# Three graph layers woven batch by batch, transposed adjacency read from memory, 12 batches' states held in SBUF for the scan

### What is the reference?

```python
def layer0(x, adj):      # W1 256x1024, W2 1024x256
    agg = epsilon * x + adj @ x
    h = silu(rmsnorm(agg @ W1 + b1) * rms_weight)
    return h @ W2 + b2
def layer1(x, adj):
    a = adj + eye; d = a.sum(-1) ** -0.5
    return relu((d[:, None] * a * d[None, :]) @ x @ W.T + b)
def layer2(x, adj):
    return relu(x @ weight[:256] + (adj @ x) @ weight[256:] + bias)
def layer3(h_e, adj):    # a scan over the 512 nodes, all 32 graphs at once
    norm_adjT = adj.T / adj.sum(-1)[:, None]   # 0 where the sum is 0
    for i in range(512):
        x_par = norm_adjT[i] @ h           # h: states so far, h_e where not yet updated
        r, z = sigmoid(split(h_e[i] @ W_ioux.T + b_ioux + x_par @ W_iouh.T + b_iouh))
        hc = tanh(h_e[i] @ W_coux.T + b_coux + (x_par * r) @ W_couh.T + b_couh)
        h[i] = z * x_par + (1 - z) * hc
    return h
for layer in (layer0, layer1, layer2, layer3):
    x = layernorm(x + layer(x, adj))
```

### What was edited?

The layers' loop is unrolled over single batches. Step i of the new program does layer 0 of batch i, layers 1 and 2 of batch i-1 and the transposes of the finished features of batch i-2, interleaved on every engine in the orders below. The transposed adjacency is a further input, made on the host, and is loaded beside the plain one, which only the row sums still read; the 16 transposes a batch and their evictions are gone. Hidden products use the two G banks too, and VectorE adds and clips the four tiles of layers 1 and 2 at once. The first 12 batches' results are written into `held`, an SBUF tensor that outlives the layers, and stay there as the scan's states; x3 is neither stored nor loaded for them. In the scan SyncE's queue begins with the first block's columns, TensorE's first products no longer wait for the weights, and the other 20 states are all issued at the start. The node-by-node part of the scan is as before apart from the place of those 12 states.

The diff, cut (removed lines of `graph_layers` and its unchanged helpers are left out):

```diff
+        def x3_at(b):
+            return held[:, b] if b < HELD else xa[b % 3]
+        def stages(i):
+            return i < NB, 0 <= i - 1 < NB, 0 <= i - 2 < NB
+        t_at = {}
...
+            def load_adjT(b):
+                sp.dma_start(adjT[b % 2][:], adjT_in[b]).then_inc(ld_adjT[b % 2], 16)
+            def load_x(b):
+                sp.dma_start(x_in[b % 2][:], x[b].rearrange("(t p) d -> p t d", p=P)).then_inc(ld_x[b % 2], 16)
+            def load_adj(b):
+                sp.dma_start(adj_in[:], adj[b].rearrange("(t p) m -> p t m", p=P)).then_inc(ld_adj, 16)
+            def store(b):
+                if b >= HELD:
+                    sp.wait_ge(x_done[2], b + 1)
+                    sp.dma_start(x3[b].rearrange("(t p) d -> p t d", p=P), xa[b % 3][:]).then_inc(out_x[b % 3], 16)
...
+            for i in range(NB + 2):
+                first, later, last = stages(i)
+                if last:
+                    store(i - 2)
+                if i + 1 < NB:
+                    sp.wait_ge(rs_done, i + 1)
+                    load_adj(i + 1)
+                if i + 2 < NB:
+                    sp.wait_ge(g_full[0], 2 * i + 2)
+                    sp.wait_ge(res_done, i + 1)
+                    load_x(i + 2)
+                if later and i + 1 < NB:
+                    sp.wait_ge(g_full[2], 2 * (i - 1) + 2)
+                    load_adjT(i + 1)
+                if i == NB:
+                    sp.wait_ge(rsT_done, 5)
...
-                    pe.wait_ge(t_evac, it * TG + g + 1)
-                def adj_transposes(s):
-                    pe.wait_ge(ld_adj[s], 16 * it + 16)
-                    for c in range(NT):
-                        group_free(TADJ[s] + c)
-                        bank = T[c % 2]
-                        for t in range(NT):
-                            last = nc.tensor.transpose(bank[:, t * P:t * P + P], adj_in[s][:, t, c * P:c * P + P],
...
+            for i in range(NB + 2):
+                first, later, last = stages(i)
+                if first:
+                    aggregate0(i)
+                if last:
+                    pe.wait_ge(x_done[2], i - 1)
+                    features(("x3", i - 2), x3_at(i - 2))
+                if later:
+                    aggregate1(i - 1)
+                if first:
+                    hidden(i, 0)
+                if later:
+                    out1(i - 1)
+                if first:
+                    hidden(i, 1)
+                    hidden_transposes(i, 0)
+                    hidden(i, 2)
+                    out0(i, 0)
+                    hidden_transposes(i, 1)
+                if later:
+                    pe.wait_ge(x_done[1], i)
+                    features(("x2", i - 1), xa[(i - 1) % 3])
+                    aggregate2(i - 1)
+                if first:
+                    hidden_transposes(i, 2)
+                    out0(i, 1)
+                    hidden(i, 3)
+                if later:
+                    out2(i - 1)
+                if first:
+                    hidden_transposes(i, 3)
+                    out0(i, 2)
+                    out0(i, 3)
+                if i == NB:
+                    pe.wait_ge(rs_done, NB)
...
+            for i in range(NB + 2):
+                first, later, last = stages(i)
+                if first:
+                    evac_g(0, i, agg[0])
+                if last:
+                    if i - 2 >= 2:
+                        act.wait_ge(out_T[i % 2], 64 * ((i - 2) // 2))
                     for c in range(DC):
+                        evac_t(("x3", i - 2), c, x3Tb[i % 2][:, c, :])
+                if later:
+                    evac_g(1, i - 1, agg[1])
+                if first:
+                    square(i, 0)
+                    silu(i, 0)
+                    square(i, 1)
+                    square(i, 2)
+                    silu(i, 1)
+                if later:
                     for c in range(DC):
...
+            for i in range(NB + 1):
+                first, later, _ = stages(i)
+                if later:
+                    norm(0, i - 1)
+                if first:
+                    diag_one(i)
+                    degree(i)
+                if later:
+                    diag_plain(i - 1)
+                if first:
+                    rms(i, 0)
+                    rms(i, 1)
+                if later:
+                    norm(1, i - 1)
+                if first:
+                    rms(i, 2)
+                    rms(i, 3)
+                if i + 1 < NB:
+                    diag_eps(i + 1)
+                if later:
+                    norm(2, i - 1)
...
+            for i in range(NB + 2):
+                first, later, last = stages(i)
+                c = i - 1
+                if later:
+                    add_out0(c, 3)
+                if last:
+                    normalize(2, i - 2)
+                if later:
+                    normalize(0, c)
+                if first:
+                    row_sums(i)
+                    residual0(i)
+                    hidden(i, 0)
+                if later:
+                    for t in range(NT):
+                        take_out(1, c, t)
+                if first:
+                    rms_scale(i, 0)
+                if later:
+                    add_relu(1, c)
+                if first:
+                    hidden(i, 1)
+                if later:
                     settle()
+                    statistics(1, c, range(NT))
+                if first:
+                    hidden(i, 2)
+                    rms_scale(i, 1)
+                if later:
+                    normalize(1, c)
+                if first:
+                    rms_scale(i, 2)
+                    add_out0(i, 0)
+                    add_out0(i, 1)
+                    hidden(i, 3)
+                if later:
+                    take_out(2, c, 0)
+                    take_out(2, c, 1)
+                if first:
+                    rms_scale(i, 3)
+                if later:
+                    take_out(2, c, 2)
+                    take_out(2, c, 3)
+                    add_relu(2, c)
                     settle()
+                    statistics(2, c, range(NT))
+                if first:
+                    add_out0(i, 2)
...
         @block.sync
         def _(sp):
+            def columns(blk, g):
+                if g >= 2:
+                    sp.wait_ge(blk_full, blk * NO + g - 1)
+                if g == 2:
+                    sp.dma_start(feats0, x3T0[blk]).then_inc(feats_ld, 16)
+                sp.dma_start(cols[g % 2], adj_cols[blk, g]).then_inc(cols_ld[g % 2], 16)
+            columns(0, 0)
+            columns(0, 1)
+            sp.dma_start(pairs[0][0:NU, :], adj_pairs).then_inc(raw_ld, 16)
+            sp.dma_start(dv[0][0:NU], dinv).then_inc(raw_ld, 16)
             for dst, src in ((wx_iou, Wx_iou), (wh_iou, Wh_iou), (wx_co, Wx_co), (wh_co, Wh_co)):
                 sp.dma_start(dst[:], src.rearrange("(c p) n -> p c n", p=P)).then_inc(w_ld, 16)
             with nc.allow_non_contiguous_dma(reason="biases, a few hundred elements"):
                 for dst, a, b in ((bias, b_ioux, b_coux), (bias2, b_iouh, b_couh)):
                     sp.dma_start(dst[:, 0:4], a.rearrange("(c p) -> p c", p=P)).then_inc(w_ld, 16)
                     sp.dma_start(dst[:, 4:6], b.rearrange("(c p) -> p c", p=P)).then_inc(w_ld, 16)
-            sp.dma_start(pairs[0][0:NU, :], adj_pairs).then_inc(raw_ld, 16)
-            sp.dma_start(dv[0][0:NU], dinv).then_inc(raw_ld, 16)
+            columns(0, 2)
+            columns(0, 3)
             sp.wait_ge(pairs_scaled, SUB - 1)
             sp.dma_start(pairs_dv, pairs[0][0:NU, :]).then_inc(pairs_st, 16)
+            sp.dma_start(feats[:], x3T[0]).then_inc(feats_ld, 16)
+            for g in range(4, NO):
+                columns(0, g)
             sp.wait_ge(pairs_st, 16)
             def sub_loads(u):
...
         @block.tensor
         def _(pe):
-            pe.wait_ge(w_ld, 16 * 8)
-            pe.wait_ge(setup, 5)
             pe.sem_inc(own_done, 1)
             def strips(o, lhsT, rhs, start, stop):
...
                 last.then_inc(blk_full, 1)
             for g in range(NO):
-                pe.wait_ge(st_ld[g], 16 * OB)
+                if g * OB >= HELD:
+                    pe.wait_ge(st_ld[g], 16 * OB)
                 products(0, g)
+            pe.wait_ge(w_ld, 16 * 8)
+            pe.wait_ge(setup, 5)
             def superblock(it, final):
                 def own(hf, s, piece):
...
...
         def _(act):
             def load_states(g):
                 for b in range(OB):
-                    act.dma_start(state[:, g * OB + b, :, :],
+                    act.dma_start(states(g * OB + b, 1)[:, 0],
                                   x3[g * OB + b].rearrange("(t p) d -> p t d", p=P)).then_inc(st_ld[g], 16)
-            for g in range(3):
+            for g in range(HELD // OB, NO):
                 load_states(g)
             act.sem_inc(blk_evac, 2)
```

(199 more changed lines are left out.)

543 lines of the change are left out of this document (158 added, 385 removed).

### What does the profiler show before the change?

How to read it: one execution, slowest core, us unless ns; L and a number is a source line. 1 busy time by engine, 2 the same in 40 slices (tenths; PEclk the granted TensorE clock), 3 DMA queues, 4 the chain that set the end, 5 groups by cost and what they waited for, 6 DMA issues and landing times. The chain is left out here.

```text
span 4693.3 us, 117480 instructions
## 1 busy us (share of the span) xinstructions
PE 4176.4 (89%) x45025; PEld 3052.9 (65%) x45025; DVE 2336.4 (50%) x8878; ACT 1635.7 (35%) x4667; POOL 1493.6 (32%) x3044
## 2 busy tenths in 40 slices
PE   7989999899889998899875989899898989989896
PEld 4556565556556555556554777777777777777775
DVE  3444444544444444444441555555555555555555
ACT  2221222222222222122211554454545445454555
POOL 1111111111111111111111555545454554545455
PEclk9999999999999999999997999999999999999998
DMA  2111111101110111111116121121203012120211
GB/s 84 30 40 36 36 31 31 45 27 31 31 45 31 40 31 31 37 35 31 31 33 212 31 77 33 40 76 40 75 25 91 25 60 56 41 75 25 85 30 25
DMA packets 270842, 222.18 MB, mean 47 GB/s; under 512 B 170256, under 2 KB 230352, under 8 KB 269392
## 3 DMA queue, kind: packets, MB, share of 16 engines
q1 hardware_dynamic: 248400, 182.69, 13.3%
q0 software_dynamic: 5120, 16.78, 1.5%
q10 hardware_dynamic: 16896, 16.78, 1.1%
HBM read 165.58 MB, written 50.63 MB: 46 GB/s over the span
## 5 line engine op out<-in xcount | busy, mean ns | idle before, releaser
L239 PE MATMUL O<-w,hT 128*128 128x256 f32 x2048 | 466.1, 381 | 25.9 <-ACT hT L333 25.9
L239 PEld LDWEIGHTS O<-w,hT 128*128 128x128 f32 x2048 | 386.5, 190 | 125.6 <-issue 77.3
L222 PE MATMUL HP<-w,agg 128*128 128x512 f32 x1024 | 456.9, 594 | 12.1 <-ACT agg L338 12.1
L519 DVE TENSOR_TENSOR hb<-HP,b1r 128x512 f32<-128x512 f32 x256 | 176.8, 691 | 450.8 <-PE HP L222 450.8
L812 PE MATMUL A<-xz,wh_iou 128*64 128x64 f32 x4096 | 291.5, 234 | 100.5 <-DVE xz L1222 74.6
L338 ACT ACTIVATE agg<-G 128x512 f32<-128x512 f32 x192 | 114.7, 597 | 743.2 <-PE G L203 743.2
L812 PEld LDWEIGHTS A<-xz,wh_iou 128*64 128x64 f32 x4096 | 205.4, 136 | 239.3 <-DVE xz L1222 190.3
L1014 ACT ACTIVATE A<-A,bias 128x32 f32<-128x32 f32 x512 | 134.0, 262 | 631.5 <-PE A L812 631.5
L452 POOL TENSOR_SCALAR ve<-mv 128x4 f32<-128x4 f32 x96 | 21.9, 228 | 1017.8 <-DVE mv L553 1017.8
L222 PEld LDWEIGHTS HP<-w,agg 128*128 128x128 f32 x1024 | 187.0, 190 | 224.3 <-issue 222.8
L812 PE MATMUL Z<-xz,wh_iou 128*64 128x64 f32 x8192 | 326.6, 222 | 0.0
(11 more groups left out here) (137 smaller groups left out, 9010.2 us busy)
## 6 DMA issues: line engine op xcount, KB each, us to landing
adj_in<-in_adj SPq DMA_DIRECT2D x32, 1024.0 KB, 5.5
pairs<-pairs_dv SPq DMA_DIRECT2D x64, 448.0 KB
x_in<-in_x SPq DMA_DIRECT2D x32, 512.0 KB, 6.4
x<-xa SPq DMA_DIRECT2D x32, 512.0 KB, 3.0
state<-x ACTq DMA_DIRECT2D x32, 512.0 KB, 10.1
newrows<-in_adj_cols SPq DMA_DIRECT2D x32, 512.0 KB, 3.9
sel<-in_adj_cols SPq DMA_DIRECT2D x32, 512.0 KB, 3.7
out<-newrows POOLq DMA_DIRECT2D x64, 256.0 KB, 4.1
```

The costliest lines, as they stand in the source:

```text
L222: last = nc.tensor.matmul(HP[q][:], agg[s][:, c, t * P:t * P + P], w1[:, c, q * 512:q * 512 + 512], start=(c == 0), stop=(c == DC - 1))
L239: last = nc.tensor.matmul(O[t % 2][:, 0:D], lhsT, rhs, start=(k == 0), stop=(k == len(pairs) - 1))
L519: nc.vector.tensor_tensor(hb[t % 2][:, q * 512:q * 512 + 512], HP[q][:], b1r[:, q * 512:q * 512 + 512], ALU.add).then_inc(h_evac, 1)
```

### How long did it take before?

| | before |
|---|---|
| time, median of 3 | 4694.37 us |
| profiled execution, its own time | 4695.09 us |
| its span | 4693.3 us |
| TensorE (PE) busy | 4176.4 us, 89% |
| VectorE (DVE) busy | 2336.4 us, 50% |
| ScalarE (ACT) busy | 1635.7 us, 35% |
| GpSimd (POOL) busy | 1493.6 us, 32% |
| mean granted TensorE clock, share of full speed | 0.969 |

### What did the forecast say?

TensorE was taken to bound the layers, busy 2215 of 2420 us, with the scan following in series. 4694 less 277 for the layers and 30 into the scan gave 4387; likeliest 4372, range 4325 to 4425 us.

### Did it help?

Faster: a run takes 7.6% less time than it did.

The changed kernel takes 4338.16 us (median of 4 runs, 4335.16 to 4339.36) against 4693.74 us: ratio 0.9242, 95% interval 0.9226 to 0.9258, or 355.6 us less. The forecast was 4372 us with a range of 4325 to 4425.

What follows compares the result with a forecast made beforehand.

Steps and rivals of the forecast that it cites:

- The sum: Layers: 92 + 155 + 65 - 35 = 277 us off; with 30 us before the scan, 4694 us becomes 4387.
- line for the transposes: Layers, TensorE: the adjacency transposes go, and with them the 92 us of PE time they hold.
- one for the idle: Layers, TensorE: of 205 us idle about 45 is kept and 155 taken off, layer 0 of the next batch filling gaps.
- one for the clock: Layers, TensorE: without such gaps the 4% the clock costs mostly returns, about 65 of 2123 us.
- Why TensorE waited: Layers: the 205 us idle comes mostly where layer 1 or 2 of a pair waits for its own statistics and normalization.
- Idle kept: Layers, TensorE: about 45 us of idle stays in the new order, 1.5 us a batch.
- first and last steps: Ends of the layers: one batch's layers stand alone with nothing to fill them, about 35 us more.
- Into the scan: Before the scan's first node: columns come first and 12 states are on chip, against ScalarE's longer queue; 30 us off.
- The strongest way to the other side: Weave's in-order queues miss each other, some 10 us stall a batch, clock falling: about 4710 us; chance of slower 0.02.

### Why was the prediction right, and what was mis-sized?

The main cause of the 355.6 us is that TensorE, which bounds the three layers, stopped waiting once layer 0 of the next batch stood between the dependent products of layers 1 and 2. In the layers its idle time fell from 209.7 to 37.3 us, and with the waits the clock's losses behind them went too. The work fell from 2219.5 to 2056.9 us. Together that is 335 us; 19 us more came out of the stretch between layers and scan, and the scan stayed within 2 us.

What the 162.7 us of busy time are made of can be worked out from the trace. Adding up the stretches of the layers in which the granted clock was 1.2 GHz gives 176.9 us before, with TensorE busy for 150.9 of them, and 23.5 us after, with 13.3 busy. At that level the same 8 transposes took 1.97 us in place of 1.04, so about half of the busy time in it is lost.

| part of the 162.7 us | us |
|---|---|
| adjacency transposes, less the clock's loss in them | 67 |
| clock, in the adjacency transposes (49.4 us of their 91.9 ran at 1.2 GHz) | 25 |
| clock, in the work that stayed | 44 |
| overlaps no longer broken: 149 waits before, 42 after, 0.2 us each (estimate) | 21 |
| not accounted for | 6 |

The same arithmetic can be held against a measured case. Gaps of 3.4 us put back into the changed kernel raised the busy time at 1.2 GHz from 13.3 to 126.3 us, which is 56.5 us of loss, and with 6.7 us for the broken overlaps that makes 63; measured were 61.7.

- **Which part carried it.** The sum had one line for the transposes (92 us), one for the idle (155) and one for the clock (65), as if each could be had alone. They cannot. With the transposes alone taken out of the old pair-by-pair order the kernel took 4673.5 us, 23 less than before: idle time rose by 50.5 us, because transposes had been standing in a wait and VectorE's work ahead of that wait became slower, and slow work gave back another 19.1, because the low clock behind the wait fell on the next product. Going on from there to the changed kernel takes a further 313 us out of the layers (2406.9 to 2094.2). That step holds the woven order and with it the edits that came along: two more banks for hidden products, VectorE's additions for four tiles at once, 12 batches that are not stored. No run takes these apart. Of the old idle time 141 us are the two kinds of wait that end with VectorE's normalization, and some 62 us are waits of up to 0.8 us for ScalarE's evictions, which more banks could have shortened without any weave. In the woven kernel 16 extra transposes a batch, as many as were removed, cost 56.6 us. The 92 us had been read where half of the transposes ran at the low clock. The lines of the sum were right for the whole change and wrong as prices of its parts.
- **Why TensorE waited: half right.** I had laid the idle time to layers 1 and 2 waiting for their own statistics and normalization. That is so for the 3.8 us waits of the finished features, 62 us in all. The 4.45 us waits, most of a further 79 us, are another thing: the layer 1 products of one batch wait for a bank that VectorE empties only after it has normalized layer 0 of the pair's other batch, at 1179.57 us, with the product starting at 1180.02. The new order changes VectorE's queue as well as TensorE's, and both waits are gone; which of the two removed the second was not tested.
- **The clock, expected to return with the gaps.** That it hangs on the gaps is shown. With a gap of 3.4 us put back into each batch of the woven kernel and nothing else changed, the layers' mean clock went from 0.99 to 0.97 and their busy time rose by 61.7 us for the same 7681 matrix instructions, beside 109.2 us of idle; gaps of 1.2 us cost 37.2 us of idle and 6.7 us of busy time with the clock at 1.00. In the old kernel the long waits were the 3.8 and 4.4 us ones. The size was met in part by luck: I had put 65 us on the work that stays, whose busy time fell by 71, but the clock's share of that is about 44; another 25 us of clock were hidden in the line for the transposes. The Trainium skill, "TensorE: Matmul & The Clock Gate", section "HAM oscillation — how this bites in real kernels", describes this for a kernel that waits on DMA: gaps between bursts of products make the clock fall, and each following burst starts slow. The traces agree on the fall, 8 transposes taking 1.97 us behind a 6.87 us gap and 1.04 us in full flow, but not on each burst: of 31 gaps of 3.4 us 6 were followed by none of it.
- **Idle kept: mis-sized.** I kept 1.5 us of idle a batch, 45 in all, and added 35 for the first and last steps. (The sum has a slip: 205 less 45 is 160, and it took off 155.) Measured are 10.6 us in the steady 1970 us, about 0.35 a batch (31 waits of up to 0.3 us for an eviction), and 26.7 us at the two ends, 37.3 in place of 80. With 71 us less of busy time where the clock's line had 65, the layers gave 335 us where the sum had 277. That the weave might leave less idle than I kept was my reason for putting the likeliest time 15 us below the sum, the right way and too little. The rule behind the 1.5 us was a guess; the chain that feeds each product could have been set against the work ahead of it, as the timeline does: `xs` is ready 3.2 us early.
- **Into the scan: mis-sized the other way.** I took 30 us off the stretch from the last feature transposes to the scan's first node, and it gave 19.1 (104.0 to 84.9). I had named ScalarE's queue, and the first product did wait 42.44 us for a mark behind the 20 state issues. But with the mark set before the issues, the first product ran 32 us earlier and node 0 only 3.4 us, since the issues stretched from 35.84 to 44.15 us while the DMA engines were full. The queue was the releaser that the trace names; removing its wait bought almost nothing. That the transfers set this stretch fits both traces and was not tested by itself.
- **The strongest way to the other side**, queues that miss each other and stall some 10 us a batch, did not happen: no wait of the steady part is longer than 0.3 us.

Together: 4387 us by the sum, less 58 for the layers, plus 11 for the stretch into the scan, less 2 for the scan, is 4338.

### What carries over to other kernels?

On an engine that bounds a stage but waits in it, ask of each piece of work whether it stands in a wait before pricing its removal: 512 transposes were worth 23 us where they stood in a wait, with their evictions, and 57 us where nothing waited. Order independent work into the waits of dependent steps first, and count a gap of 3 to 4 us as more than its length, here 3.4 us of idle and in the mean 1.9 us of longer busy time behind it. Look at the clock of the stretch from which a price is read: the transposes' 92 us held 25 us of low clock, which stayed behind when they went. When a trace says that a product waits for a bank, look at what stands before the eviction in the other engine's queue. When a trace names a queue as the releaser, look at whether the DMA engines are already busy throughout before moving instructions in it.

### What did the runs show of the hardware that was not expected?

Behind a gap of the same 3.41 us the clock sometimes fell and sometimes did not: in 6 of 31 cases 24 instructions took 4.55 us, in the others 6.1 to 7.3.

VectorE's four scalings of 128x256 took 1.38 us alone, 2.59 us beside one copy and one addition of 128x512 on GpSimd (kernel before), and 3.90 us beside two of each (the old kernel without its adjacency transposes), ending within 0.2 us of GpSimd's last (1225.93 and 1225.78 us). Taken one by one, the scaling that meets a 1.26 us addition takes 1.42 us and one in the clear 0.40. That put 1.3 us a pair on TensorE's wait, on top of the work taken out of it. Not every VectorE operation is held up: the row-sum reduction over 128x2048 took 2.28 us beside such an addition and 2.29 without. The Trainium skill, "SBUF — State Buffer", section "SBUF: two separate sides", says that GpSimd and VectorE, the latter in its two-port modes or with two SBUF inputs, share a pair of ports as an exclusive lock, held for a whole instruction; these durations fit that, and no run here isolates it.

The issue of a DMA is not a fixed price for the queue that makes it: 20 loads of 512 KB took ScalarE's queue 35.84 us, and 44.15 us when further loads ran beside them.
